# Sharing the first chunk's complex rotations between VectorE and GpSimd in a four-layer sequence block

### What is the reference?

```python
def sconv(x, phazor_c, last_conv_c):             # written as an FFT; it is the recurrence s[t] = p*s[t-1] + x[t]
    p = jnp.tanh(jnp.abs(phazor_c)) * jnp.exp(1j * jnp.angle(phazor_c))
    ...
def body(h, p):                                  # four layers
    y = sconv(_silu(layernorm(h, l1w, l1b)), pr + 1j * pi, lr + 1j * li)
    h = h + y * scl
    y = _silu(jnp.einsum('bld,fd->blf', layernorm(h, l2w, l2b), w1) + b1_)
    return h + jnp.einsum('blf,df->bld', y, w2) + b2_

x = x + (layernorm(scan(body, layernorm(x) @ Win.T + bin)) @ Wout.T + bout)
w = (nibbles(base_packed) - 8.0) * scales + w_ortho
x = x + layernorm(x) @ w.T
```

### Which lines change?

`shared(m)` is true for the mixers 1 to 9. For them `rotate_and_turn` on GpSimd writes `z[1] = y * sin`, while VectorE writes `z[0] = y * cos`; once VectorE's first scan is done, GpSimd writes that scan times cos into `y`, and VectorE turns back only `z[1]`. VectorE builds the tables of layers 2 and 3 at the end of slot 0, with the rows of W2T of these layers as scratch, and ScalarE's copies into these rows wait for it. On GpSimd, the bias addition of tile 0 moves ahead of the mixer's work in slot 8, and the addition of weight tile 0 moves behind the carry and the MLP's rstd in slot 1. On TensorE, the second transposes of the front move ahead of the weight's, and slots 1 to 7 get 5 or 11 matmuls of 128x512 whose results nobody reads, behind the transposes for the next mixer.

```diff
@@ -98,6 +98,10 @@
         chunk, g = divmod(tile, TILES_PER_CHUNK)
         first = chunk * CHUNK + g % R * P
         return dram[g // R, first:first + P, :]
+
+    def shared(m):
+
+        return m is not None and 0 < m < BACK
 
     def filling(n):
 
@@ -294,6 +298,7 @@
         ff_used = sem("ff_used")
         rotation_ready, power_step = sem("rotation_ready"), sem("power_step")
         tables_shared, table_step = sem("tables_shared"), sem("table_step")
+        late_tables_ready, scanned, turned_back = sem("late_tables_ready"), sem("scanned"), sem("turned_back")
         prep_hi_ready, offsets_ready, deq_ready = sem("prep_hi_ready"), sem("offsets_ready"), sem("deq_ready")
 
         var_w_ready = [sem(f"var_w_ready{i}") for i in range(2)]
@@ -406,7 +411,8 @@
                     sp.dma_start(rows(out, bk), xr[:, bk % 4, :]).then_inc(stored[bk % 4], 16)
                 if n == 2 * (LAYERS - 1):
 
-                    sp.wait_ge(table_step, TABLE_STEPS * (LEVELS - SHARED_LEVELS) * (LAYERS - 1))
+                    b, k = TURN["front", TILES_PER_CHUNK - 1, 1]
+                    sp.wait_ge(filled[b], k + 1)
                     sp.dma_start(bout_rows[:, :], bout.rearrange("(a v) -> a v", a=1).to_broadcast([P, V])).then_inc(bout_loaded, 16)
                 load_middle(n - MID + 2)
             for i in range(4):
@@ -467,6 +473,18 @@
                 pool.wait_ge(w_loaded[w % 2], 32 * (w // 2 + 1))
                 nc.gpsimd.tensor_tensor(w_nat[w % 2], w_deq, w_nat[w % 2], ALU.add).then_inc(w_ready, 1)
 
+            def rotate_and_turn(m):
+
+                l = layer(m)
+                pool.wait_ge(y_rotated, 2 * m + 1)
+                pool.wait_ge(mixed, m)
+                if l >= 2:
+                    pool.wait_ge(late_tables_ready, 1)
+                nc.gpsimd.tensor_tensor(z[:, 1, :], y[:, :], turn[:, l, 1, :], ALU.mult).then_inc(y_rotated, 1)
+                pool.wait_ge(y_rotated, 2 * m + 2)
+                pool.wait_ge(scanned, m)
+                nc.gpsimd.tensor_tensor(y[:, :], z[:, 0, :], turn[:, l, 0, :], ALU.mult).then_inc(turned_back, 1)
+
             power_steps = [0]
 
             def square(lev):
@@ -508,7 +526,7 @@
             def double_table(lev, l):
 
                 n = 1 << lev
-                room = [h[:, 1, :], yn[:, :]] if l == 1 else [bout_rows[:, 0:HALF], bout_rows[:, HALF:V]]
+                room = [h[:, 1, :], yn[:, :]]
                 parts = [room[i][:, 0:2 * n].rearrange("p (c j) -> p c j", c=2) for i in range(2)]
                 for i in range(2):
                     nc.gpsimd.tensor_scalar(parts[i], turn[:, l, :, 0:n], power[:, lev, i, l:l + 1], None,
@@ -522,7 +540,7 @@
                 table_steps[0] += 2
                 pool.wait_ge(table_step, table_steps[0])
 
-            TABLES = {0: [(1, 6), (1, 7), (1, 8)], 1: [(2, 6), (2, 7)], 2: [(2, 8)], 3: [(3, 6), (3, 7)], 4: [(3, 8)]}
+            TABLES = {0: [(1, 6), (1, 7), (1, 8)]}
             assert SHARED_LEVELS == 6 and LEVELS == 9 and LAYERS == 4
             for n in SLOTS:
                 m, g, fr = mixer_of(n), final_of(n), fronts_of(n)
@@ -553,17 +571,22 @@
                     double_table(lev, l)
                 if mid is not None:
                     root_w(1, mid)
-                if w == 0:
-                    add_ortho(w)
+                if n + 1 == MID:
+                    bias(middle_of(n + 1))
+                if shared(m):
+                    rotate_and_turn(m)
                 if m is not None and m + STAGES_PER_CHUNK < STAGES:
                     carry(m)
                 if mlp_of(n + 1) is not None:
                     root(1, mlp_of(n + 1))
+                if w == 0:
+                    add_ortho(w)
                 if n >= 0:
                     for f in fr[3:] if n == 0 else fr[1:]:
                         for q in after(f):
                             root_w(0, q)
-                bias(middle_of(n + 1))
+                if n + 1 > MID:
+                    bias(middle_of(n + 1))
 
 
         @block.scalar
@@ -656,6 +679,8 @@
                 act.wait_ge(filled[b], k + 1)
                 if m > 0:
                     act.wait_ge(y_rotated, 2 * m)
+                if m > 0 and shared(m - 1):
+                    act.wait_ge(mixed, m)
                 nc.scalar.activation(y[:, :], bank[b][:, :], ACT.Silu, bias=col("ln1_b", layer(m)),
                                      scale=col("ln1_w", layer(m))).then_inc(drained[b], 1)
 
@@ -690,6 +715,7 @@
                     if filling(n) and m is not None:
                         normalise(0, m, n)
                     if n == 1:
+                        act.wait_ge(late_tables_ready, 1)
                         for i in range(4, 6):
                             prep_out(i, 0)
                     if c > 0:
@@ -1028,14 +1054,14 @@
                     dve.wait_ge(drained[b], k + 1)
                     if m == 0:
                         dve.wait_ge(decay_ready, 1)
-                    if 0 < l and m < STAGES_PER_CHUNK and st == 0:
-
-                        dve.wait_ge(table_step, TABLE_STEPS * (LEVELS - SHARED_LEVELS) * l)
+                    if l == 1 and m < STAGES_PER_CHUNK and st == 0:
+
+                        dve.wait_ge(table_step, TABLE_STEPS * (LEVELS - SHARED_LEVELS))
                     if mid is not None and mid > 0:
 
                         b, k = TURN["middle", mid - 1, 1]
                         dve.wait_ge(filled[b], k + 1)
-                    for part in range(2):
+                    for part in range(1 if shared(m) else 2):
                         vv.tensor_tensor(z[:, part, :], y[:, :], turn[:, l, part, :], ALU.mult).then_inc(y_rotated, 1)
                 if m is not None:
                     scans = []
@@ -1043,31 +1069,40 @@
                         dve.wait_ge(state_ready, 2 * (m - STAGES_PER_CHUNK + 1))
                     for part in range(2):
                         dve.wait_ge(y_rotated, 2 * m + part + 1)
-                        scans.append(step(vv.tensor_tensor_scan(
+                        scan = vv.tensor_tensor_scan(
                             z[:, part, :], decay[:, l:l + 1].to_broadcast([P, CHUNK]), z[:, part, :],
-                            state[:, l, st, part:part + 1], ALU.mult, ALU.add)))
+                            state[:, l, st, part:part + 1], ALU.mult, ALU.add)
+                        if shared(m) and part == 0:
+                            scan.then_inc(scanned, 1)
+                        else:
+                            scans.append(step(scan))
                 if w == 0:
                     unpack(w)
                 if m is not None:
 
-                    settle(scans[1])
+                    settle(scans[-1])
+                    if shared(m):
+                        dve.wait_ge(scanned, m)
                     if m + STAGES_PER_CHUNK < STAGES:
                         if m >= 2:
                             dve.wait_ge(z_last_turned, 2 * (m - 1))
                         vv.tensor_copy(z_last[:, m % 2, :], z[:, :, CHUNK - 1]).then_inc(z_last_ready, 1)
                         dve.wait_ge(z_last_ready, m + 1)
                     back = [step(vv.tensor_tensor(z[:, part, :], z[:, part, :], turn[:, l, part, :], ALU.mult))
-                            for part in range(2)]
+                            for part in ([1] if shared(m) else range(2))]
                     src = h_in if l == 0 else h
                     if l > 0:
 
                         b, k = TURN["W2", m - BATCH]
                         dve.wait_ge(drained[b], k + 1)
-                    settle(back[0])
+                    if shared(m):
+                        dve.wait_ge(turned_back, m)
+                    else:
+                        settle(back[0])
                     if m == 1:
                         dve.wait_ge(table_step, TABLE_STEPS * (LEVELS - SHARED_LEVELS))
-                    step(vv.scalar_tensor_tensor(h[:, st, :], z[:, 0, :], col("scl", l), src[:, st, :],
-                                                 ALU.mult, ALU.add))
+                    step(vv.scalar_tensor_tensor(h[:, st, :], y[:, :] if shared(m) else z[:, 0, :], col("scl", l),
+                                                 src[:, st, :], ALU.mult, ALU.add))
                     settle()
                     vv.scalar_tensor_tensor(h[:, st, :], z[:, 1, :], col("scl", l), h[:, st, :],
                                             ALU.mult, ALU.add).then_inc(mixed, 1)
@@ -1084,6 +1119,11 @@
                 if n >= 0:
                     for f in fr[3:] if n == 0 else fr[1:]:
                         front_stats(f)
+                if n == 0:
+                    for lev in range(SHARED_LEVELS, LEVELS):
+                        for l in range(2, LAYERS):
+                            double_table(lev, l, l + 1)
+                    vv.memset(small[:, 13, :], 0.0).then_inc(late_tables_ready, 1)
 
 
         @block.tensor
@@ -1274,13 +1314,14 @@
                         if j + 2 < FT:
```

(8 more changed lines are left out.)

### Where does the old version spend its time?

The page is one execution under the profiler, slowest core; times in us unless marked ns, Lnnn a source line. Parts: engine busy times, 40 slices in busy tenths (PEclk is TensorE's granted clock), DMA queues, the critical chain, the costliest instruction groups (busy, mean ns, idle before and its releaser), DMA issues.

```text
span 899.7 us, 11601 instructions
## 1 busy us (share of the span) xinstructions
PE 827.5 (92%) x3826; PEld 633.0 (70%) x3826; DVE 601.0 (67%) x1265; ACT 430.8 (48%) x769; POOL 363.7 (40%) x534
## 2 busy tenths in 40 slices
PE   4677778877999999999999999999999999999998
PEld 3565556555777777777777787777777777788886
DVE  6658988987677776767676766766666665344442
ACT  4655667675454545556454535455444444412111
POOL 4777886555244443444343433332222223112210
PEclk8898898997999999999999999999999999999999
DMA  8213221321021122222021211111111111121221
GB/s 282 82 40 126 83 94 59 106 71 47 24 71 47 70 71 71 71 71 71 24 72 71 70 48 47 48 48 47 47 48 47 47 47 48 47 94 47 94 71 47
DMA packets 18705, 61.07 MB, mean 68 GB/s; under 512 B 1939, under 2 KB 3030, under 8 KB 18646
## 3 DMA queue, kind: packets, MB, share of 16 engines
q1 hardware_dynamic: 18596, 60.32, 19.3%
q10 hardware_dynamic: 50, 0.01, 0.0%
HBM read 43.55 MB, written 16.78 MB: 67 GB/s over the span
## 4 chain that ended last, share of the span: by engine, by line
PE 81%; DVE 6%; ACT 6%; POOL 3%; issue 3%; DMA 0%; ACTq 0%; POOLq 0%; DVEq 0%
PE bank L1129 15%; PE bank L1130 15%; PE bank L1131 15%; PE bank L1272 11%; PE bank L1123 6%; PE bank L1176 5%; PE bank L1116 4%; PE bank L1109 3%; PE bank L1256 3%; PE bank L1257 3%; PE bank L1262 3%; ACT normed L586 3%; POOL rstd L446 1%; DVE bn_w L867 1%; DVE z L1046 1%
## 5 line engine op out<-in xcount | busy, mean ns | idle before, releaser
L1129 PE MATMUL bank<-w_hi,x_hi 128*128 128x512 f32 x512 | 210.7, 412 | 0.0
L1130 PE MATMUL bank<-w_lo,x_hi 128*128 128x512 f32 x512 | 202.4, 395 | 0.0
L1131 PE MATMUL bank<-w_hi,x_lo 128*128 128x512 f32 x512 | 202.3, 395 | 0.0
L721 ACT ACTIVATE ff<-bank,par 128x512 f32<-128x512 f32 x128 | 84.5, 686 | 172.6 <-PE bank L1262 172.5
L446 POOL TENSOR_TENSOR rstd<-var,minus_half 128x4 f32<-128x4 f32 x72 | 77.5, 1077 | 206.1 <-DVE var L887 206.0
L894 DVE TENSOR_TENSOR xr<-bank,xr 128x512 f32<-128x512 f32 x128 | 86.4, 690 | 93.1 <-PE bank L1131 93.1
L429 POOL TENSOR_TENSOR rstd_w<-var_w,minus_half 128x1 f32<-128x1 f32 x64 | 48.2, 753 | 227.1 <-DVE var_w L874 225.9
L1272 PE MATMUL bank<-ff,W2T 128*128 128x512 f32 x256 | 128.2, 600 | 5.8 <-ACT ff L721 5.8
L586 ACT ACTIVATE normed<-bank,shift,rstd 128x128 f32<-128x128 f32 x288 | 107.5, 467 | 33.6 <-POOL shift L448 33.5
L882 DVE BATCH_NORM_STATS2 bn<-bank 128x6 f32<-128x256 f32 x144 | 54.6, 421 | 91.1 <-PE bank L1109 90.9
L1131 PEld LDWEIGHTS bank<-w_hi,x_lo 128*128 128x128 f32 x512 | 96.3, 188 | 23.6
(11 more groups left out here) (138 smaller groups left out, 1346.4 us busy)
## 6 DMA issues: line engine op xcount, KB each, us to landing
xr<-in_L_attn_x_dram SPq DMA_DIRECT2D x36, 512.0 KB, 4.1
out_dram<-xr SPq DMA_DIRECT2D x32, 512.0 KB, 2.9
xin<-in_L_attn_x_dram SPq DMA_DIRECT2D x26, 512.0 KB, 3.4
xr<-in_L_ffn_w_ortho_dram SPq DMA_DIRECT2D x8, 512.0 KB, 3.3
xr<-n_L_ffn_base_packed_dram SPq DMA_DIRECT2D x8, 256.0 KB, 3.6
xr<-in_L_attn_W_dram SPq DMA_DIRECT2D x1, 1024.0 KB, 5.1
z<-in_L_attn_Win_dram SPq DMA_DIRECT2D x1, 512.0 KB, 7.2
normed<-in_L_attn_Wout_dram SPq DMA_DIRECT2D x1, 512.0 KB, 6.0
```

The source lines that it names most:

```text
L721: nc.scalar.activation(ff[:, j % 2, :], bank[b][:, :], ACT.Silu, bias=col("b1", layer(c) * FT + j)).then_inc(drained[b], 1)
L1129: mm(ps, hi, w_h, start=first, stop=False)
L1130: mm(ps, hi, w_l, start=False, stop=False)
L1131: return mm(ps, lo, w_h, start=False, stop=last)
```

### What were the times without the change?

| | before |
|---|---|
| time, median of 3 (lowest, highest) | 901.29 us (900.79 to 901.55) |
| the profiled execution: time, span | 901.54 us, 899.7 us |
| busy over the span | PE 92%, DVE 67%, ACT 48%, POOL 40% |
| chain that ended last | PE 81%, DVE 6%, ACT 6%, POOL 3%, issue 3% |
| from 67.5 to 90 us | DVE busy 19.67 us, POOL 15.96 us, granted clock of PE 0.85 |
| from 90 to 112.5 us | DVE busy 21.15 us, POOL 18.59 us, granted clock 0.85 |
| from 112.5 to 135 us | DVE busy 19.98 us, POOL 18.68 us, granted clock 1.00 |
| from 135 to 157.5 us | DVE busy 18.74 us, POOL 13.86 us, granted clock 0.85 |
| from 202.5 to 225 us | DVE busy 17.73 us, POOL 11.95 us, granted clock 0.77 |
| one scan of 128x512 (64 of them) | 1306 ns on average |
| one GpSimd addition of 128x1024 (32 of them) | 2388 ns on average |

### What happened to the run time?

The kernel needs nearly the same time, 0.38% more.

The changed kernel took 904.72 us (median of 6, 904.31 to 905.33) beside 901.50 us of the kernel before (900.79 to 901.87): a ratio of 1.0038, 95% interval 1.0028 to 1.0048. It is slower by 3.2 us.

What follows compares the result with a forecast made beforehand. No engine was taken as full in slots 1 to 9, the chain alternating between MLP path and mixer; later slots were TensorE-bound. 1.6 + 0.8 + 1.5 + 3.0 less 1.0 gave 5.9 us: 895.4 us, range 891.0 to 899.8.

Steps and rivals of the forecast that it cites:

- A shared mixer is 1.3 us shorter, less 1.0 us in all for collisions: Slots 1 to 9: one multiplication dropped before and one behind the scans, 1.3 us less; GpSimd's collisions with scans cost 1.0.
- 1.6 us for slots 2 and 4: Sum's entry for slots 2 and 4, where MLP paths close behind cap the gain at about 1 us each.
- fits beside a scan: Shared mixers: GpSimd's own multiplication, about 1.15 us, runs while VectorE scans, though it may slow the scan.
- The mixer ends last in slots 1, 2, 4 and 9 only, and the gain is capped there: MLP paths close behind the mixer cap the gain at about 1 us each in slots 2 and 4; slot 9 gives 0.8.
- The tables on VectorE: a late start of 1 to 2 us, won back in slot 1, net 0: About 9 us of tables in a 6.85 us gap delay first mixers; slot 1's lost collision offsets it, slot 2 starts later.
- The added matmuls hold the clock: 1.5 us in the odd slots: Slots 3, 5 and 7: opening transposes fall from 1.09 us towards slot 6's 0.63, 0.5 to 0.9 us each, together 1.5.
- Slot 8 gives 3.0 us: Slot 8: faster matmuls and the bias leaving the chain give 3.0 us together after some loss.
- The term for the clock: Slot 8: 3.28 us of matmuls at half clock may fall to 1.7.
- The term for the bias: Slot 8: 2.29 us of bias addition leave the chain.
- The case named as the strongest way to the other side: GpSimd's multiplications stretch both scans by 1 us, rstd comes late, tables delay slots 0 and 1 by 3 us: 904 us.

### Why was the prediction wrong?

The main cause is the sharing itself. With the sharing alone taken out of the changed kernel, the time fell from 904.7 to 900.1 us. In a shared mixer VectorE and GpSimd do not work side by side, they take turns. A scan of 128x512 takes 1.28 us by itself. Beside GpSimd's multiplication of 1.27 us it took 2.40 us, while the multiplication lost nothing (1.28 us with VectorE idle), and the two-column copy behind the second scan took 1.06 us instead of 0.17, because it ended only with GpSimd's second multiplication. With GpSimd's two multiplications cut to half their width, VectorE's own instructions unchanged, the multiplication was 0.54 us shorter, the pair of scans was 0.54 us shorter and so was the copy. So a multiplication moved to GpSimd still stands in VectorE's time, only at about GpSimd's price. In numbers: without its two multiplications VectorE reached the scans 0.5 us and the additions 0.6 us sooner, but the first scan grew by 1.12 us and the copy by 0.89; 6.67 us for a mixer became 7.61.

The Trainium skill states this as a rule (SBUF — State Buffer, section "SBUF: two separate sides"): the port pair that the two engines share "is an **exclusive lock**, not a bandwidth split", against VectorE instructions with two inputs from SBUF and those in a two-port mode. The 2.40 us scan and the 1.06 us copy agree with it, and the kernel with multiplications of half width agrees in size. The Trainium skill also says (GPSIMD Engine Reference, section 8, "Key points") that VectorE is about twice as fast for elementwise work; here 0.69 against 1.27 us for a multiplication of 128x512 agrees.

Point by point:

- *A shared mixer is 1.3 us shorter, less 1.0 us in all for collisions; 2.4 us won in slots 2, 4 and 9, 1.4 after the collisions.* This is the step that failed. (The sum carries 1.6 us for slots 2 and 4, where the text says about 1 us each, without a reason.) Each shared mixer of the slots 2 to 7 was 0.94 us longer than one without a collision, and the sharing cost 4.6 us. Slot 2 became 0.6 us longer, slot 4 0.65 us shorter (1.2 with the sharing out), and mixer 9 took 11.47 us instead of 10.75. The price of GpSimd's multiplication was estimated nearly right (1.15, measured 1.27 us) and "fits beside a scan" was not: the sum treated the two engines as parallel but for 1.0 us in nine mixers. The trace of the kernel before held the warning: in slot 2 a pair of scans took 3.35 us beside GpSimd's tables, and 2.45 us in slot 6 where GpSimd was idle. It was read as something that the change removes, when the change puts such a collision into every mixer. GpSimd beside those scans of slot 2, in the kernel before:

```profile
91.65 0.76 POOL L518 TENSOR_TENSOR turn<-bout_rows 128x256 f32<-128x256 f32 x1
92.38 1.64 POOL L520 TENSOR_TENSOR turn<-bout_rows 128x256 f32<-128x256 f32 x1
```

- *The mixer ends last in slots 1, 2, 4 and 9 only, and the gain is capped there.* The cap works for a gain only. At 7.61 us the mixer also became the last in slot 6, which went from 15.80 to 16.35 us, and slot 7 went from 15.95 to 16.61; with the sharing out they were back at 15.78 and 15.80.
- *The tables on VectorE: a late start of 1 to 2 us, won back in slot 1, net 0.* The start came out at the upper end in the changed kernel, 65.86 instead of 63.98 us, and beyond it in the four other traces with these tables on VectorE (66.5 to 67.5); the 9 us of the tables was 9.8. The way back was mis-sized and in the wrong place. With the sharing out, building them on VectorE instead of GpSimd cost about 2.5 us (900.13 against 897.65). Slot 1 won nothing by it: without the sharing it took 20.67 us with the tables on VectorE and 20.61 with them on GpSimd, each time less than the 20.96 before, and GpSimd's late weight addition (2.35 us) stood in its chain. The gain came in slot 4, 1.2 us, where the mixer fell from 8.3 to 6.7 us as it no longer met a table, and in slot 3, 1.0 us, where the granted clock was 1.00 instead of 0.90 too.
- *The added matmuls hold the clock: 1.5 us in the odd slots.* Right mechanism, too small. Without them the time rose by 4.3 us (904.7 to 909.0, the slower one from four executions between 905.4 and 909.7), and without sharing they are worth 2.6 us. The slots 3, 5 and 7 took 17.8 us without them and 16.9, 16.0 and 16.6 with them. The estimate took only the first transposes; without the added matmuls the granted clock in slot 5 was 0.50 from 141 to 146 us, over the MLP's first matmuls too, and eight transposes behind these took 1.71 us instead of 0.87. But they do not always hold the clock: in the kernel with only the sharing taken out the same 11 matmuls stood ahead of slot 5, the granted clock from 141 to 146 us was 0.66 against 1.00 in the changed kernel, and the slot took 16.96 us instead of 16.01; in the changed kernel slots 3 and 7 had 0.90 on average. In slot 2 they cost something, 0.6 us: there five of them stood in the chain for 1.16 us.
- *Slot 8 gives 3.0 us.* It gave 0.9, 24.41 to 23.47 us, and 2.5 with the sharing out. The term for the clock (3.28 us of matmuls to 1.7) came out: on TensorE's timeline they fell from 3.44 to 1.89 us, and the `y` of mixer 8 came 1.7 us earlier in the slot. But it came out just so in the kernels without the added matmuls, without the sharing, and with the tables on GpSimd; only the new orders are in all of these, and no kernel without them was run. The term for the bias was the one that missed: the bias addition left the rstd, but it moved in front of the shared multiplication. The chain of the changed kernel in slot 8:

```profile
193.02 2.36 POOL xr L447
195.38 2.16 POOL z L483
197.57 2.40 DVE z L1072
```

  GpSimd's addition ends at 195.4, its multiplication stretches to 2.16 us behind VectorE's first scan (itself stretched to 3.35 us by the addition), and then the second scan stretches behind GpSimd's second multiplication: this mixer took 10.07 us. Even unshared it took 8.79 us, against 6.67 before, since the bias addition stands beside its scans.

Put on one after the other, the parts read so: against the kernel before, the added matmuls and orders gave 3.4 us (897.65 against 901.04), the tables on VectorE took back 2.5, and the sharing 4.6, together 3.7 us slower, where 3.2 were measured side by side. These steps add up by the way they are formed, so their sum proves nothing; another order gives other sizes (the sharing cost 6.3 us without the added matmuls, 16.7 with the tables on GpSimd). The case named as the strongest way to the other side, both scans stretched by 1 us, a late rstd on GpSimd, tables that hold up the first slots by 3 us, 904 us in all, is near to what happened: one scan and the copy were stretched and slot 1 began late, while in slot 6 the rstd began at once behind its variance. "Slower" had been given a chance of 0.05, far too small. How the gain of 3.4 us divides between the added matmuls and each of the new orders was not run.

### What carries over to other kernels?

Before an elementwise operation moves to GpSimd "beside" VectorE, look in the trace for a VectorE instruction that already ran beside a GpSimd one: if it was longer than its twins, expect the two to take turns and the move to pay only where VectorE is idle or off the chain. Price the move as nearly GpSimd's duration added to the chain (here 2.0 us for two multiplications of 1.27) against what VectorE saves (1.1 us), and add whatever stands in front of it in GpSimd's queue. Ask of each bundled change what it is worth alone: here the part that looked like a side measure, matmuls that only keep TensorE's clock up, gave 2.6 to 4.3 us, and the title's part took it away.

### What did the runs show of the hardware that was not expected?

The start of a record does not tell which engine works. The stretched scan of the changed kernel's slot 9 begins 0.04 us ahead of GpSimd's multiplication and still took 2.39 us, while the scan before it, with GpSimd not multiplying, took 1.28. VectorE and then GpSimd:

```profile
214.98 1.28 DVE L1072 TENSOR_TENSOR_SCAN z<-decay,state,z 128x512 f32<-128x512 f32 x1
217.52 2.39 DVE L1072 TENSOR_TENSOR_SCAN z<-decay,state,z 128x512 f32<-128x512 f32 x1 [1.25 <-POOL z L483]
```

```profile
216.21 1.27 POOL L483 TENSOR_TENSOR z<-y,turn 128x512 f32<-128x512 f32 x1
217.56 1.27 POOL L486 TENSOR_TENSOR y<-z,turn 128x512 f32<-128x512 f32 x1
```

And TensorE's granted clock followed what it did in the pause before a slot, but not by that alone. In the changed kernel, with 11 matmuls of 128x512 (2.8 us) in the pause before slot 5, the granted clock from 135 to 157.5 us was 1.00; without them it was 0.85 (third number from the end; the first row is the changed kernel):

```profile
135.00:157.50 22.50, 19.57 (x93) 13.47 (x93) 20.99 (x45) 14.64 (x30) 16.97 (x19) 1.00 0.27 93
135.00:157.50 22.50, 16.15 (x68) 11.50 (x68) 19.54 (x41) 12.53 (x26) 14.70 (x19) 0.85 0.27 95
```

With the same 11 matmuls (2.76 us) in that pause and the sharing left out, the clock still fell, to 0.66 from 141 to 146 us, and eight transposes in this stretch of the chain took 1.50 us instead of 0.87:

```profile
143.45 1.50 PE bank L1163 x8
```

Why it held in the one kernel and fell in the other is not shown.
